# Four biases moved from one-row TensorE products to VectorE additions, and the one-hot mask rows in bfloat16

**Trace summary.** The page is one execution under the profiler, slowest core; times in us unless marked ns, Lnnn a source line. Parts: engine busy times, 40 slices in busy tenths (PEclk is TensorE's granted clock), DMA queues, the critical chain, the costliest instruction groups (busy, mean ns, idle before and its releaser), DMA issues.

```text
span 1430.1 us, 17951 instructions
## 1 busy us (share of the span) xinstructions
PE 1286.3 (90%) x7040; PEld 960.6 (67%) x7040; DVE 733.2 (51%) x1695; ACT 419.8 (29%) x909; POOL 79.7 (6%) x69
## 2 busy tenths in 40 slices
PE   6889998998999989888788899989989999898888
PEld 5568574765766769666666775747657667796656
DVE  4543287695447456424433333886944474564241
ACT  3523020221232342424442321212212323514241
POOL 0000000000110120000000000000001101200000
PEclk9999999998999999999996899999989999999999
DMA  9100000000000000000000000000000000000000
GB/s 372 44 1 0 0 1 1 0 1 0 1 0 1 1 1 1 2 1 8 1 8 1 0 0 1 1 0 1 0 1 1 1 1 1 1 1 1 1 1 16
DMA packets 3411, 17.01 MB, mean 12 GB/s; under 512 B 256, under 2 KB 2304, under 8 KB 2816
## 3 DMA queue, kind: packets, MB, share of 16 engines
q1 hardware_dynamic: 2896, 14.12, 2.5%
q10 hardware_dynamic: 432, 1.75, 0.3%
HBM read 14.82 MB, written 1.05 MB: 11 GB/s over the span
## 4 chain that ended last, share of the span: by engine, by line
PE 59%; DVE 24%; ACT 8%; issue 7%; POOL 2%; DMA 0%; DVEq 0%; POOLq 0%; ACTq 0%
PE bank L654 54%; ACT scr L1247 4%; DVE scr L1722 3%; DVE scr L1739 3%; DVE scr L1738 3%; DVE scr L1721 3%; PE bank L671 2%; DVE scr L1664 1%; DVE scr L1706 1%; DVE scr L1654 1%; DVE negmax L1586 1%; DVE scr L1511 1%; PE bank L1058 1%; DVE stat L1503 1%; POOL rstd L2039 1%
## 5 line engine op out<-in xcount | busy, mean ns | idle before, releaser
L654 PE MATMUL bank<-pack,scr 128*128 128x512 f32 (+2 forms) x944 | 324.6, 492 | 17.6 <-DVE scr L1664 10.7
L654 PE MATMUL bank<-XnT,pack 128*128 128x256 f32 x1024 | 269.2, 406 | 22.4 <-DVE scr L1664 12.4
L654 PEld LDWEIGHTS bank<-pack,scr 128*128 128x128 f32 x944 | 177.8, 195 | 136.7 <-issue 97.4
L654 PE MATMUL bank<-scr,pack 128*128 128x256 f32 x944 | 237.8, 393 | 13.3 <-DVE scr L1664 9.3
L654 PEld LDWEIGHTS bank<-XnT,pack 128*128 128x128 f32 x1024 | 204.4, 204 | 62.5 <-DVE scr L1664 14.4
L654 PEld LDWEIGHTS bank<-scr,pack 128*128 128x128 f32 x944 | 184.3, 197 | 47.8 <-DVE scr L1664 12.7
L1664 DVE TENSOR_TENSOR scr<-bank,scr 128x256 f32<-128x256 f32 x112 | 47.2, 424 | 137.1 <-ACT scr L1296 135.3
L1296 ACT ACTIVATE scr<-bank 128x256 f32<-128x256 f32 x112 | 41.9, 383 | 235.7 <-PE bank L654 174.8
L1247 ACT ACTIVATE scr<-bank,negmax 128x256 f32<-128x256 f32 (+1 forms) x256 | 82.7, 444 | 95.7 <-DVE negmax L1586 95.6
L1225 ACT ACTIVATE scr<-bank 128x512 f32<-128x512 f32 (+7 forms) x112 | 50.9, 473 | 193.8 <-PE bank L671 100.8
L1496 DVE TENSOR_TENSOR X<-bank,X 128x512 f32<-128x512 f32 x32 | 22.1, 692 | 137.4 <-PE bank L654 137.4
(11 more groups left out here) (177 smaller groups left out, 1480.7 us busy)
## 6 DMA issues: line engine op xcount, KB each, us to landing
pack<-pack_dram SPq DMA_DIRECT2D x1, 6408.0 KB, 17.9
pack<-pack_dram SPq DMA_DIRECT2D x1, 2052.0 KB, 29.7
pack<-pack_dram SPq DMA_DIRECT2D x1, 1595.0 KB, 24.3
X<-x SPq DMA_DIRECT2D x4, 256.0 KB, 18.5
pack<-pack_dram SPq DMA_DIRECT2D x1, 1024.0 KB, 20.0
out_dram<-X SPq DMA_DIRECT2D x4, 256.0 KB, 2.1
pack<-pack_dram ACTq DMA_DIRECT2D x1, 911.5 KB, 7.2
pack<-pack_dram SPq DMA_DIRECT2D x1, 657.5 KB, 25.4
```

What stands on the lines that cost most here:

```text
L654: return pe.matmul(o, l, r, start=start, stop=stop, skip_group_check=True)
```

**Old kernel.**

| what | value |
|---|---|
| time, median of 3 runs | 1429.94 us (1424.03 to 1432.27) |
| profiled execution | 1431.87 us, span 1430.1 us |
| TensorE matmuls (PE) busy | 1286.3 us, 90% |
| VectorE (DVE) busy | 733.2 us, 51% |
| ScalarE (ACT) busy | 419.8 us, 29% |
| mean granted TensorE clock | 0.961 |
| chain that ended last | PE 59%, DVE 24%, ACT 8%, issue 7% |

**Computes.**

```python
# x: (4, 256, 256); L0_ffn has 8 experts of rank 32, the best two for each token
x = x + L0_attn_a(layernorm(x))     # ends in  ctx @ Wo + bo
x = x + L0_ffn(layernorm(x))        # mask = one_hot(expert), times a1, a3, a2
x = x + L0_attn_b(layernorm(x))
x = x + L0_ffn(layernorm(x))
x = x + L1_attn_a(layernorm(x))
x = x + L1_ffn(layernorm(x))        # gelu(x @ proj1.T + b1) @ proj2.T + proj2_bias
x = x + L1_attn_b(layernorm(x))     # qkv = x @ Wqkv.T + bqkv (one k and v of 16); ctx @ out_w.T + out_b
x = x + L1_ffn(layernorm(x))
```

**Modification.** The bias of the first attention's output, of the last attention's output and of the feed-forward block is added to X on VectorE, behind the layer norm that reads X without it (for the first attention behind the copy of V). The bias of V is added in the copy that drains its bank. The one-hot mask and the spread rows become bfloat16; the spread rows arrive with the masks and are cast at the start. `residual` first waits for VectorE's own earlier steps.

```diff
@@ -120,12 +120,6 @@
         identb = sb("identb", [P, P], BF16)
         negb = sb("negb", [P, P], BF16)
         neglb = sb("neglb", [P, P], BF16)
-
-        BROW = dict(a_bo=(32, 0, D), d_bv=(32, D, HD), d_bo=(64, 0, D), f_b2=(96, 0, D))
-
-        def bias_row(name):
-            r0, off, n = BROW[name]
-            return w("ones")[r0:r0 + 1, :], w("m_spread")[r0:r0 + 1, off:off + n]
 
         half = sb("half", [P, 1])
         sin_t = sb("sin_t", [P, NT, 8])
@@ -199,7 +193,8 @@
         rw = alternate(lambda s: sb(f"rw{s}", [P, 4, NT]))
         onehot = alternate(lambda s: sb(f"onehot{s}", [P, NT, 2, E]))
         onehotw = alternate(lambda s: sb(f"onehotw{s}", [P, NT, 2, E]))
-        onehotT = alternate(lambda s: sb(f"onehotT{s}", [2 * E, T]))
+        onehotT = alternate(lambda s: sb(f"onehotT{s}", [2 * E, T], BF16))
+        spreadb = sb("spreadb", [2 * E, 2 * ER], BF16)
 
         rot, rtmp, bV, prod, sc, pw = [], [], [], [], [], []
         for s in range(S):
@@ -734,15 +729,14 @@
                 o = claim(pe, ("vp", 1, s))
                 for a in range(NT):
                     last = group(o[:, a * HD:(a + 1) * HD],
-                                 [bias_row("d_bv")]
-                                 + [(XnT[s][:, c, a * P:(a + 1) * P], wv[:, c, :]) for c in range(KD)])
+                                 [(XnT[s][:, c, a * P:(a + 1) * P], wv[:, c, :]) for c in range(KD)])
                 last.then_inc(full[ring.bank(("vp", 1, s))], 1)
 
             def scores(k, su):
 
                 s, u = su
                 if (k, s, u) == (0, 0, 0):
-                    pe.wait_ge(const_ready, 5)
+                    pe.wait_ge(const_ready, 6)
                 if u == 0:
                     wait_drained(pe, ("q", k, s, 0))
                     wait_drained(pe, ("kp", k, s))
@@ -801,7 +795,7 @@
                 transposes(("ctxT", k, s), lambda t, a: ctxn[s][:, a, t * P:(t + 1) * P], KD)
 
             def out_proj(k, s):
-                name, bias = (("a_wo", "a_bo"), ("d_wo", "d_bo"))[k]
+                name = ("a_wo", "d_wo")[k]
                 if k == 0 and s == 0:
                     pe.wait_ge(loaded[2], 16)
                 wait_drained(pe, ("ctxT", k, s))
@@ -809,8 +803,7 @@
                 o = claim(pe, ("y", k, s))
                 for a in range(NT):
                     last = group(o[:, a * D:(a + 1) * D],
-                                 [bias_row(bias)]
-                                 + [(ctxT[s][:, c, a * P:(a + 1) * P], wo[:, c, :]) for c in range(KD)])
+                                 [(ctxT[s][:, c, a * P:(a + 1) * P], wo[:, c, :]) for c in range(KD)])
                 last.then_inc(full[ring.bank(("y", k, s))], 1)
 
             def router(k, s):
@@ -840,7 +833,7 @@
             def spread(k, s):
                 r = (k, s)
                 wait_drained(pe, ("oh", r))
-                ex = w("m_spread", 2 * E).rearrange("p (i n) -> p i n", i=2)
+                ex = spreadb[:, :].rearrange("p (i n) -> p i n", i=2)
                 for i in range(2):
                     o = claim(pe, ("ex", r, i))
                     for t in range(KER):
@@ -1187,8 +1180,7 @@
                     claim(pe, ("fy", r))
                 o = bank[ring.bank(("fy", r))]
                 last = group(o[:, a * D:(a + 1) * D],
-                             [bias_row("f_b2")]
-                             + [(HT[s][:, m, a * P:(a + 1) * P], w2[:, m, :]) for m in range(HT1)])
+                             [(HT[s][:, m, a * P:(a + 1) * P], w2[:, m, :]) for m in range(HT1)])
                 if a == NT - 1:
                     last.then_inc(full[ring.bank(("fy", r))], 1)
 
@@ -1489,8 +1481,14 @@
                 step(ins)
                 settle()
 
+            def bias_in(name, s):
+
+                step(dve.tensor_tensor(X[s][:, :, :], X[s][:, :, :],
+                                       w(name).unsqueeze(1).broadcast_to([P, NT, D]), ALU.add))
+
             def residual(key, s, n=NT * D):
 
+                settle()
                 wait_full(dve, key)
                 xf = X[s][:, :, :].rearrange("p a d -> p (a d)")
                 dve.tensor_tensor(xf, psum(key, n), xf, ALU.add).then_inc(drain_of(key), 1)
@@ -1513,6 +1511,11 @@
                     if a < NT - 1:
                         link(ins)
                 ins.then_inc(xn_ready[s], 1)
+                if k > 4:
+                    dve.wait_ge(xn_ready[s], nth(s, NORMS, k + 1))
+                    if s == 0:
+                        dve.wait_ge(loaded[5 if k == 6 else 6], 16)
+                    bias_in("d_bo" if k == 6 else "f_b2", s)
 
             def queries(k, s, name, scale):
                 bq = w(name)
@@ -1551,6 +1554,7 @@
                 key = ("vp", 0, s)
                 wait_full(dve, key)
                 dve.tensor_copy(Vp[s][:, :, :, 0:HD], psum(key, NT, NB, HD)).then_inc(drain_of(key), 1)
+                bias_in("a_bo", s)
 
             def qkv_b(_, s):
                 queries(1, s, "d_bq", HD ** -0.5)
@@ -1567,7 +1571,8 @@
                 wait_full(dve, key)
                 o = psum(key, NT, HD)
                 for j in range(NB):
-                    ins = dve.tensor_copy(Vp[s][:, :, j, 0:HD], o)
+                    ins = dve.tensor_tensor(Vp[s][:, :, j, 0:HD], o,
+                                            w("d_bv").unsqueeze(1).broadcast_to([P, NT, HD]), ALU.add)
                     if j < NB - 1:
                         link(ins)
                 ins.then_inc(drain_of(key), 1)
@@ -1979,7 +1984,9 @@
                 dve.tensor_copy(levb[:, :, :],
                                 raw[:, 2 * P:2 * P + nl].rearrange("p (l i) -> p l i", l=LEVELS - FIRST))\
                    .then_inc(const_ready, 1)
-                dve.tensor_copy(own16[:, :], raw[:, 2 * P + nl:]).then_inc(const_ready, 1)
+                no = own16.shape[1]
+                dve.tensor_copy(own16[:, :], raw[:, 2 * P + nl:2 * P + nl + no]).then_inc(const_ready, 1)
+                dve.tensor_copy(spreadb[:, :], raw[0:2 * E, 2 * P + nl + no:]).then_inc(const_ready, 1)
                 dve.tensor_copy(neglb[:, :], raw[:, P:2 * P]).then_inc(const_ready, 1)
 
             def angles(_, s):
...
-    spread_rows[32, 0:D] = a["L0_attn_a_bo"]
-    spread_rows[32, D:D + HD] = a["L1_attn_b_Wqkv_b"][D + HD:]
-    spread_rows[64, 0:D] = a["L1_attn_b_out_b"]
-    spread_rows[96, 0:D] = a["L1_ffn_proj2_bias"]
...
-             m_spread=spread_rows, m_w1=kt(a["L0_ffn_W1"].T), m_w3=kt(a["L0_ffn_W3"].T),
+             m_w1=kt(a["L0_ffn_W1"].T), m_w3=kt(a["L0_ffn_W3"].T),
...
-    masks = np.concatenate([np.where(j > i, f(NEG), f(0)), np.where(j < i, f(NEG), f(0)), levels.reshape(P, -1), own16], 1)
+    masks = np.concatenate([np.where(j > i, f(NEG), f(0)), np.where(j < i, f(NEG), f(0)), levels.reshape(P, -1), own16,
+                            spread_rows], 1)
```

More of the change, by code:

```diff
@@ L2163, in lay_out @@
         dict(own_rows=(i // HD % 2 == j[:, 0:2]).astype(f),
-             tri_up=(i <= j).astype(f), low_strict=(i > j).astype(f), ones=np.ones((P, P), f),
+             tri_up=(i <= j).astype(f), low_strict=(i > j).astype(f),
              c_alog=rows(a["L1_attn_a_A_log"]), iota=rows(np.arange(E, dtype=f)),
@@ L2169, in lay_out @@
              a_vfold=kt(vfold.reshape(D, 64)), a_b2=np.tile(a["L0_attn_a_bkv2h"], P // HD).reshape(P, 1),
-             a_wo=kt(a["L0_attn_a_Wo"])),
+             a_wo=kt(a["L0_attn_a_Wo"]), a_bo=rows(a["L0_attn_a_bo"])),
         dict(m_g=kt(a["L0_ffn_Wg"].T),
              m_a=kt(np.concatenate([a["L0_ffn_A1"].reshape(ER, D), a["L0_ffn_A3"].reshape(ER, D)], 0).T),
-             m_spread=spread_rows, m_w1=kt(a["L0_ffn_W1"].T), m_w3=kt(a["L0_ffn_W3"].T),
+             m_w1=kt(a["L0_ffn_W1"].T), m_w3=kt(a["L0_ffn_W3"].T),
              m_b1=kt(a["L0_ffn_B1"].transpose(0, 2, 1).reshape(ER, F)),
@@ L2185, in lay_out @@
         dict(d_wq=kt(units(qkvw[0:D].T)), d_bq=col(units(qkvb[None, 0:D])), d_wk=kt(kw),
-             d_bk=kbias.reshape(P, 1), d_wv=kt(qkvw[D + HD:].T), d_wo=kt(a["L1_attn_b_out_w"].T)),
-        dict(f_w1=kt(a["L1_ffn_proj1"].T), f_b1=col(a["L1_ffn_proj1_bias"]), f_w2=kt(a["L1_ffn_proj2"].T)),
+             d_bk=kbias.reshape(P, 1), d_bo=rows(a["L1_attn_b_out_b"]), d_bv=rows(qkvb[D + HD:]), d_wv=kt(qkvw[D + HD:].T), d_wo=kt(a["L1_attn_b_out_w"].T)),
+        dict(f_w1=kt(a["L1_ffn_proj1"].T), f_b1=col(a["L1_ffn_proj1_bias"]), f_w2=kt(a["L1_ffn_proj2"].T),
+             f_b2=rows(a["L1_ffn_proj2_bias"])),
     ]
```

**Effect.** Faster: a run takes 2.5% less time than it did.

| | before | after |
|---|---|---|
| time, median of 4 runs | 1428.62 us | 1392.47 us |
| range of the runs | 1424.03 to 1432.27 us | 1390.39 to 1394.77 us |
| span of the profiled execution | 1430.1 us | 1389.8 us |
| TensorE busy | 1286.3 us | 1238.0 us |
| VectorE busy | 733.2 us | 743.4 us |

The ratio is 0.9747 with a 95% interval of 0.9718 to 0.9776: 36 us less (32 to 40).

What follows compares the result with a forecast made beforehand. The prediction took TensorE, busy 90% of the span, to bound the kernel where the change acts. It summed 1430 - 30 (TensorE) + 4 (VectorE) = 1404 us, with a range of 1391 to 1417 us.

Steps and rivals of the forecast that it cites:

- the one-row products: On TensorE, 32 one-row products of 256 columns at 0.83 us give 26.5 us; eight of 16 columns give an estimated 4 us.
- four full products: Near the end on TensorE, four behind a one-row pair were read at 0.86 us of a 1.69 us repeat.
- the discount on the time taken off TensorE: Beside score streams and routing work another engine ends the wait, so three quarters of some 40 us count: 30 us.
- The term of the mask: In eight spreads on TensorE, four single bfloat16 products take 0.7 us, saving about 1.2 us each, 10 us.
- VectorE's additions: Sixteen additions of 512 columns behind the norm, 0.69 us each, 11 us; most hidden, 4 us counted.
- The way to a kernel that is not faster: TensorE's saving becomes waiting and all 11 us on VectorE delay queues: 1441 us; within 0.5% 0.05, slower 0.02.

**Why the prediction came near, and which terms were off.**

**The main cause is the one-row products, and they were almost wholly on the path.** With the forty products left out and nothing put in their place, the kernel took 1401.22 us against 1432.17 us, 32 us of the 36 us that the change gave. The granted clock was 0.962 to 0.963 there against 0.957 to 0.961, for which an estimate is 2 us (in the runs of the kernel before, 0.957 and 0.964 lie 7 us apart), so that 30 to 32 us are the products' own. The prediction read a one-row product, which the trace shows as a pair of instructions, at 0.83 us from the start times and sized the forty at about 30 us; that held. (What it calls four full products are four instructions, two products; the sum is not touched.)

**A one-row product was dear for the change of shape, not for its work.** A float32 pair in a run of full products costs 0.43 us. A one-row pair among them cost 0.83 us, because the run broke on the way in and on the way out. With each bias product made a full 128-row product, a bias and the two products behind it repeated in 1.30 us in place of 1.69 us, and the kernel fell by 20 us to 1409.65 us with no product less (4 to 5 us of this go, by estimate, with a higher clock). With each one-row product issued twice, the second pair added just 0.43 us at each place, and the kernel rose by 16.5 us. So nearly half of a one-row product's price was the break. The duration column hides it: one such instruction shows a mean of 443 ns, little more than the 393 to 406 ns of full ones. It is the distance between starts that shows it.

The Trainium skill, page "TensorEngine Tiling (Array Packing)", section "Tiling Modes", says that a change of the tiling mode drains TensorE. The runs agree with this as far as they go: 0.39 us at each place went with the change of shape, though no trace here shows a drain by name, nor that one row and 128 rows are two modes. Its page "TensorE: Matmul & The Clock Gate", section "Why this matters for your kernels", says that a single product over 32 rows takes the time of one over 128. The trace agrees for one row: the second one-row pair cost 0.43 us, as a full pair does.

**The step that failed is the discount on the time taken off TensorE: "I count three quarters, 30 us".** The prediction supposed that a quarter of that time would turn into waiting for other engines, in the products and in the mask alike. This let some 23 us of the products' 30.5 us show, and 7.5 us of the mask's 10 us; the runs gave 30 to 32 us and 4 us (0.6 to 7.4). The one factor was too low for the first term and, by the measured 4 us, too high for the second; that the two misses partly cancel is luck. The forecast was 26 us less, the measured change 36 us less, and 1392.47 us lies 1.5 us above the lower end of the stated range.

The products stand ahead of residuals, and VectorE's wait for the bank there fell from 137.4 to 111.4 us over the kernel. Two stretches from one norm to the next, each with one residual that waits for two one-row products and with a granted clock of 1.00 in both traces, fell by 1.57 and 1.64 us, against 1.66 us reckoned. The kernel before, then the kernel after (start and end, length in us, then busy us of TensorE, its weight loads, VectorE, ScalarE and GpSimd with counts, the granted clock, DMA share and GB/s):

```profile
615.05:633.98 18.93, 16.10 (x90) 11.69 (x88) 4.78 (x14) 7.14 (x13) 0.70 (x1) 1.00 0.00 1
633.98:642.53 8.55, 7.86 (x37) 6.22 (x36) 2.69 (x8) 0.60 (x1) 0.70 (x1) 1.00 0.00 0
```

```profile
606.50:623.86 17.36, 14.45 (x87) 11.77 (x86) 5.49 (x15) 7.14 (x13) 0.69 (x1) 1.00 0.00 1
623.86:630.77 6.91, 6.22 (x32) 5.27 (x31) 3.38 (x10) 0.60 (x1) 0.70 (x1) 1.00 0.00 0
```

So the products' own share was near to one.

**The term of the mask was right in size on TensorE, but less of it showed.** The prediction gave the eight spreads of the one-hot mask 10 us of TensorE's time. Its 0.7 us for four bfloat16 products stood on none of its rows; the trace of the kernel after shows 0.60 us, and TensorE is free 1.38 us earlier in a spread, 11 us for eight. The bfloat16 rows alone gave 4 us (0.6 to 7.4), and an estimated 6 us between executions of equal clock. In six of the eight spreads VectorE ends the wait: in one read closely its masking starts 0.73 us earlier, and TensorE, freed 1.38 us earlier, waits for it. In the other two, TensorE has other products queued behind the spread, and the 1.38 us came through in full. The spreads themselves became 7.7 us shorter from trace to trace; that the kernel gained less went with a lower clock, 0.956 against 0.961, and whether the mask brings that lower clock stays open.

**VectorE's additions were about right.** The prediction let 4 us of the 11 us show. Leaving them out changed the ratio to the kernel before from 0.9747 to 0.9725, 3 us, within the noise of both. Behind the norm they run while TensorE transposes and multiplies. The way to a kernel that is not faster, in which TensorE's saving turns into waits and all 11 us of the additions delay other work, did not happen in either half.

**What the prediction left out is the clock.** The products, the mask and the additions, each taken alone, sum to 32 + 4 - 3 = 33 us, against 36 us measured; the intervals cover the difference. TensorE's granted clock moves as well: it was 0.966 to 0.973 in the runs of the kernel after and 0.957 to 0.964 in thirteen runs of the kernel before. In one stretch, between two norms at the same place of the schedule, both kernels do the same stages. The kernel before, then the kernel after, with the columns as above:

```profile
738.76:758.95 20.19, 17.55 (x76) 11.85 (x73) 5.67 (x17) 4.02 (x6) 0.70 (x1) 0.75 0.03 9
```

```profile
719.23:733.53 14.30, 11.24 (x71) 8.22 (x69) 5.67 (x17) 3.91 (x6) 0.69 (x1) 1.00 0.04 14
```

The stretch is 5.9 us shorter. It lost two one-row products (1.7 us at the price of the full clock); the rest goes with a mean clock of 1.00 in place of 0.75: all of it at 2.4 GHz, where the kernel before had part of the stretch at 1.2 GHz. Elsewhere the clock went the other way: one stage of the kernel after took 57.60 us at 0.91, where the kernel before took 53.33 us at 1.00. How much of the 36 us is the clock's stays open: in the four runs of the kernel after, a higher clock didn't go with a shorter time (0.966 with 1391.54 us, 0.973 with 1393.41 us).

**What to carry to other kernels.**

Read the price of a small product from the distance between the starts of its neighbours, and not from its own duration; a one-row product among full ones cost 0.83 us here, where a second one behind it, or one made to full rows, cost 0.43 us. A bias can go to another engine's slack at a point where nobody waits, such as behind the norm that reads the residual, or be written as a product of the same shape as those around it, which gave 20 us here (4 to 5 us of them, by estimate, with the clock) with no work moved. For each term of the sum ask separately which engine ends its wait: a product in front of a residual paid nearly in full; a spread in front of VectorE's masking paid 0.73 of 1.38 us, and all of it where other products stood queued behind it.

**What was not expected of the hardware.**

Executions of one kernel differ in time together with their clock by more than the smaller parts of this change are worth. In the runs of the kernel before, a mean granted clock of 0.957 went with 1434.84 us and 0.964 with 1427.47 us. In those with the bfloat16 mask alone it ran from 0.955 (1432.64 us) to 0.965 (1420.05 us), 12.6 us apart. A change worth 6 us could be seen there only between executions of equal clock.
